# Attention rewritten: steps that run 22 behind their maxima, paired maxima, the maxima's pieces on GpSimd

**Trace summary.** The page is one execution under the profiler, slowest core; times in us unless marked ns, Lnnn a source line. Parts: engine busy times, 40 slices in busy tenths (PEclk is TensorE's granted clock), DMA queues, the critical chain, the costliest instruction groups (busy, mean ns, idle before and its releaser), DMA issues. The chain is left out here.

```text
span 3267.9 us, 42926 instructions
## 1 busy us (share of the span) xinstructions
PE 2563.5 (78%) x12543; PEld 1378.2 (42%) x12543; DVE 1938.9 (59%) x4351; ACT 1305.9 (40%) x2332; POOL 48.7 (1%) x69
## 2 busy tenths in 40 slices
PE   3188459995989758999999999995368787758796
PEld 1133236663557422334334333323235554445564
DVE  6859944444122448888878877824834469972323
ACT  2134323332331440566656656672135554412212
POOL 0000000000000002000000000000000000000000
PEclk7599779997999875899999999997689998969989
DMA  2100010000000132010111011001000000000000
GB/s 82 55 0 0 0 39 14 13 13 13 1 0 1 39 117 77 11 31 21 31 31 30 22 31 38 4 2 34 0 1 1 1 1 1 1 30 0 26 0 26
DMA packets 70599, 68.16 MB, mean 21 GB/s; under 512 B 12689, under 2 KB 68241, under 8 KB 70417
## 3 DMA queue, kind: packets, MB, share of 16 engines
q1 hardware_dynamic: 70416, 65.93, 6.8%
HBM read 48.72 MB, written 16.78 MB: 20 GB/s over the span
## 5 line engine op out<-in xcount | busy, mean ns | idle before, releaser
L1332 DVE TENSOR_REDUCE att_mx<-att_MX 128x1 f32<-128x512 f32 (+3 forms) x1280 | 706.8, 605 | 140.1 <-DVEq L1330 134.2
L1315 ACT ACTIVATE att_Pr<-att_ST 128x1024 f32<-128x1024 f32 (+3 forms) x640 | 550.8, 894 | 334.3 <-ACTq L1314 331.9
L1227 PE MATMUL att_MX<-att_K,att_Q 96*128 96x512 bf16 (+3 forms) x1280 | 469.5, 370 | 53.8 <-PEq L1224 49.9
L1196 PE MATMUL att_ST<-att_Q,att_K 99*128 99x512 bf16 (+3 forms) x1280 | 435.3, 353 | 16.1 <-PEq L1268 14.5
L1210 PE MATMUL att_OV<-att_Pr,att_Vg 128*32 128x512 f32 (+3 forms) x2560 | 301.1, 542 | 0.1
L1196 PEld LDWEIGHTS att_ST<-att_Q,att_K 99*128 99x128 bf16 x1280 | 122.4, 98 | 283.7 <-issue 232.7
L1227 PEld LDWEIGHTS att_MX<-att_K,att_Q 96*128 96x128 bf16 x1280 | 126.6, 99 | 226.2 <-issue 177.9
L712 PE MATMUL cmx_pF<-cmx_xm,cmw_Wfk 128*128 128x512 f32 x256 | 129.3, 653 | 22.5 <-PEq L710 22.5
L922 PE MATMUL ffn_pF<-ffn_fT,ffn_w1T 128*128 128x512 f32 x256 | 117.7, 616 | 17.3 <-PEq L920 17.3
L721 PE MATMUL cmx_pO<-cmw_Wfv,cmx_kf 128*128 128x256 f32 x512 | 114.6, 380 | 7.2 <-PEq L719 7.2
L1230 PE MATMUL att_MX<-att_above,identb 128*128 128x128 bf16 x512 | 119.5, 234 | 0.0
(11 more groups left out here) (331 smaller groups left out, 4049.9 us busy)
## 6 DMA issues: line engine op xcount, KB each, us to landing
qk_pieces<-qkv_piece SPq DMA_DIRECT2D x48, 256.0 KB, 2.8
att_Q<-qk_pieces SPq DMA_DIRECT2D x192, 64.0 KB, 2.2
att_K<-qk_pieces SPq DMA_DIRECT2D x192, 64.0 KB, 2.2
nrm_xin<-in_x SPq DMA_DIRECT2D x8, 512.0 KB, 3.8
cmx_xin<-in_x SPq DMA_DIRECT2D x8, 512.0 KB, 3.8
out<-x SPq DMA_DIRECT2D x8, 512.0 KB, 2.9
nrm_wmod<-in_L_wmod SPq DMA_DIRECT2D x2, 1536.0 KB, 10.0
ffw_w<-in_w SPq DMA_DIRECT2D x2, 1024.0 KB, 6.9
```

Source lines behind the costliest of these rows:

```text
L1196: mm = pe.matmul(ST[:, e % 2, hh, r0:], K[0:ROWS, eg[1], n // CT, h, n % CT * P:(n % CT + 1) * P], Q[0:ROWS, eg[1], c, h, r0:], start=True ...
L1227: mm = pe.matmul(bank[:, 0:cols], Q[0:KQ, mxg[1], c, h, rr * P:(rr + 1) * P], K[0:KQ, mxg[1], w, h, 0:cols], start=True, stop=not last)
L1315: act.activation(Pr[:, e % 4, :, r0:], ST[:, e % 2, :, r0:], ACT.Exp).then_inc(p_ready, 1)
L1332: return dve.tensor_reduce(mx[:, c % 2, h * CT + rr, w:w + 1], MX[:, (u[0] - 1) % 3, 0:cols], AX.X, ALU.max)
```

**Starting point.**

| | us |
|---|---|
| median of the runs | 3268.66 |
| span of the profiled execution | 3267.9 |
| TensorE (PE) busy | 2563.5 |
| VectorE (DVE) busy | 1938.9 |
| ScalarE (ACT) busy | 1305.9 |
| GpSimd (POOL) busy | 48.7 |
| att maxima, reductions (L1332) | 706.8 |
| att exponentials (L1315) | 550.8 |
| att maxima, matmuls (L1227) | 469.5 |
| att scores, matmuls (L1196) | 435.3 |
| att PV, matmuls (L1210) | 301.1 |

**Task.**

```
def proj(w, bias):
    y = x @ w + bias
    return y.reshape(b, t, H, HD).transpose(0, 2, 1, 3)
q = proj(wq, bq)
k = proj(wk, bk)
v = proj(wv, bv)
scale = 1.0 / np.sqrt(HD).astype(np.float32)
scores = jnp.einsum('bhqd,bhkd->bhqk', q, k) * scale
mask = jnp.triu(jnp.full((t, t), NEG, jnp.float32), k=1)
attn = jax.nn.softmax(scores + mask, axis=-1)
out = jnp.einsum('bhqk,bhkd->bhqd', attn, v)
out = out.transpose(0, 2, 1, 3).reshape(b, t, d)
```

**Change tried.** Maxima and scores no longer lie a whole group apart: the steps of scores follow 22 steps behind the steps of maxima, over the groups' borders, so there are 22 steps with maxima alone, 298 with both and 22 with scores alone, and then what is left of the last PV and its output. Maxima use three products of pieces (48 rows) rather than six; two heads lie on rows 0 to 47 and 64 to 111 and are reduced by one instruction over 1024 columns. Both pairs are issued ahead of a step's scores, then their masks. PSUM has three banks of scores (one head each), four of maxima (two pairs) and one of PV. The exponential takes one head at a time. The negated maxima are split into pieces on GpSimd. Rows of q and k that the layout needs filled are set ahead of the first load, and the loads wait for that. q and k are stored by twice as many transfers, half as large.

```diff
+    LAG = 22
+    MAIN, REST = 3 * DA, 3 * DA
-        Pr = r.sb("Pr", [P, 4, 2, CH])
+        Pr = r.sb("Pr", [P, 2, GH, CH])
-        ST = r.ps("ST", [P, 2, 2, CH])
-        MX = r.ps("MX", [P, 3, CH])
+        ST = r.ps("ST", [P, 3, CH])
+        MX = r.ps("MX", [P, 2, 2, CH])
...
+        def st_bank(x):
+            return 1 if x == HEADS - 1 else x % 3
+
+        def exps_before(x, first):
+            if first and x < 3:
+                return 0
+            return {HEADS - 1: 2, 0: 0, 1: 2, 2: 0}.get(x, 1)
...
+            def maxima(c, n):
+                rr, w = n % CT, c - n // CT
+                last = n // CT == 0
+                cols = (rr + 1) * P if last else CH
...
+                for p in range(2):
+                    pe.wait_ge(mx_free, 1)
+                    pe.sem_inc(mx_free, -1)
+                    for half in range(2):
+                        k = slice(64 * half, 64 * half + MAIN)
+                        mm = pe.matmul(MX[:, (u[0] + p) % 2, half, 0:cols],
+                                       Q[k, mxg[1], c, 2 * half + p, rr * P:(rr + 1) * P],
+                                       K[k, mxg[1], w, 2 * half + p, 0:cols], start=True, stop=not last)
+                    if not last:
+                        mm.then_inc(mx_done, 1)
+                if last:
+                    for p in range(2):
+                        for half in range(2):
+                            mm = pe.matmul(MX[:, (u[0] + p) % 2, half, cols - P:cols], identb[:], above[:],
+                                           start=False, stop=True)
+                        mm.then_inc(mx_done, 1)
+                u[0] += 2
+
+            def scores_t(eg, e, h):
+                c, n = STEPS[e]
+                x = GH * e + h
+                need = exps_before(x, first and eg is mxg)
+                if need:
+                    pe.wait_ge(p_ready, need)
+                    pe.sem_inc(p_ready, -need)
                 r0 = (n - CT * c) * P if n >= CT * c else 0
+                rows = MAIN + 3 + REST if h < 2 else 64 + MAIN + 3
+                bank = ST[:, st_bank(x)]
+                mm = pe.matmul(bank[:, r0:], K[0:rows, eg[1], n // CT, h, n % CT * P:(n % CT + 1) * P],
+                               Q[0:rows, eg[1], c, h, r0:], start=True, stop=(n < CT * c))
...
+            for j in range(NS if mxg is not None else LAG + 2):
+                eg, e = now_at(j, mxg, old)
+                if mxg is not None:
+                    maxima(*STEPS[j])
                 if eg is not None:
...
+                    for h in range(GH):
+                        scores_t(eg, e, h)
+                eg, e = before_at(j, mxg, old)
+                if eg is not None:
...
+                    pv(eg, e)
...
+                for h in range(GH):
+                    act.wait_ge(st_done, 1)
+                    act.sem_inc(st_done, -1)
+                    act.activation(Pr[:, e % 2, h, r0:], ST[:, st_bank(GH * e + h), r0:], ACT.Exp).then_inc(p_ready, 1)
...
+                return dve.tensor_reduce(mx[:, c % 2, :, p, rr, w], MX[:, (u[0] - 1) % 2, :, 0:cols], AX.X, ALU.max)
...
             def _(sp):
+                sp.wait_ge(filled, 4)
                 for a in range(2):
...
             def _(pool):
+                pool.memset(K[96:P, :, :, 2:4], 1.0).then_inc(filled, 1)
+                pool.memset(K[0:DA, :, :, 2:4], 0.0).then_inc(filled, 1)
+                pool.drain()
```

More of the change, by code:

```diff
@@ L970 @@
 GH = 4
[L971 to L973 removed]
+STORES = 16 * 3 * 2 * KD
 def phase_qkv(kit, S, early):
@@ L1037, in step @@
                     if now:
-                        act.wait_ge(stored[now[1]], 96)
-                        act.sem_inc(stored[now[1]], -96)
+                        act.wait_ge(stored[now[1]], STORES)
+                        act.sem_inc(stored[now[1]], -STORES)
                         split(now[1], 0)
@@ L1137, in phase_attention @@
     ident, identb, V, qk = S["ident"], S["identb"], S["V"], S["qk"]
+    STEPS = [(c, n) for c in range(NC)[::-1] for n in range(CT * (c + 1))]
+    NS = len(STEPS)
+    LAG = 22
+    MAIN, REST = 3 * DA, 3 * DA
+    ENDS = {c: max(j for j, s in enumerate(STEPS) if s[0] == c) for c in range(NC)}
+    MAX_TURN = {(ENDS[c] + 2) % NS: c for c in range(NC)}
+    OUT_TURN = {(ENDS[c] + LAG + 2) % NS: c for c in range(NC)}
+    HEADS = NS * GH
+    MR = 3 * 2 * CT
+    N2 = 2 * B
     with Room(nc, "att") as r:
@@ L1164, in load @@
-        def load(sp, i, a, c):
[L1166 to L1182, removed]
+        LOADS = 16 * 12
@@ new lines, in st_bank @@
+        def st_bank(x):
[4 more added lines that the diff above has]
+            return {HEADS - 1: 2, 0: 0, 1: 2, 2: 0}.get(x, 1)
+        def load(sp, i, a, c):
+            for t, m, pair, single in ((Q, 0, 0, 0), (K, 1, 1, 2)):
+                for half in range(2):
+                    src = qk[m, bass.ds(i, 1), GH * a + 2 * half:GH * a + 2 * half + 2, :, :, c * CH:(c + 1) * CH]
+                    main, rest = 64 * half, DA if half else MAIN + 3
+                    for at, n, k in ((main, pair, 2), (main + 2 * DA, single, 1), (rest, 0, 3)):
+                        sp.dma_start(t[at:at + DA * k, a, c, 2 * half:2 * half + 2],
+                                     src[:, :, n:n + k].rearrange("a h n d t -> (n d) (a h) t")).then_inc(in_q[a][c], 16)
@@ L1183, in sp_group, with max_rows, renew @@
+        def max_rows(sp, a, c):
+            sp.wait_ge(mrow_ready, 1)
+            sp.sem_inc(mrow_ready, -1)
+            for half in range(2):
+                at = 64 * half + MAIN
+                sp.dma_start(Q[at:at + 3, a, c, 2 * half:2 * half + 2].rearrange("n h (r p) -> n (h r) p", p=P),
+                             mrow[half * MR:(half + 1) * MR, c]).then_inc(m_in[c], 16)
+        def sp_group(sp, g, old, fresh):
+            def renew(c):
+                if fresh is not None:
                     sp.wait_ge(qk_free, 1)
@@ L1184, in sp_group @@
                     sp.sem_inc(qk_free, -1)
[L1185 to L1193, removed]
+                    load(sp, fresh[0], fresh[1], c)
+            renew(3)
+            if old is not None:
+                max_rows(sp, old[1], 0)
+            renew(2)
+            max_rows(sp, g[1], 3)
+            renew(1)
+            renew(0)
@@ new lines, in sp_group, with now_at, before_at, turns_at @@
+            max_rows(sp, g[1], 2)
+            max_rows(sp, g[1], 1)
+        def now_at(j, mxg, old):
+            return (mxg, j - LAG) if j >= LAG else (old, NS + j - LAG)
+        def before_at(j, mxg, old):
+            return (mxg, j - LAG - 1) if j > LAG else (old, NS + j - LAG - 1)
+        def turns_at(j, mxg, old):
+            t_max = t_out = None
+            if j in MAX_TURN and (old if MAX_TURN[j] == 0 else mxg) is not None:
+                t_max = MAX_TURN[j]
+            if j in OUT_TURN and (mxg if OUT_TURN[j] == NC - 1 else old) is not None:
+                t_out = OUT_TURN[j]
+            return t_max, t_out
@@ new lines, in pe_group @@
+        def pe_group(pe, mxg, old, first=False):
+            def maxima(c, n):
+                rr, w = n % CT, c - n // CT
+                last = n // CT == 0
+                cols = (rr + 1) * P if last else CH
+                if rr == 0 and c == NC - 1:
+                    pe.wait_ge(in_q[mxg[1]][w], LOADS)
+                    pe.sem_inc(in_q[mxg[1]][w], -LOADS)
+                for p in range(2):
+                    pe.wait_ge(mx_free, 1)
+                    pe.sem_inc(mx_free, -1)
+                    for half in range(2):
+                        k = slice(64 * half, 64 * half + MAIN)
[6 more added lines that the diff above has]
+                    for p in range(2):
+                        for half in range(2):
+                            mm = pe.matmul(MX[:, (u[0] + p) % 2, half, cols - P:cols], identb[:], above[:],
[9 more added lines that the diff above has]
+                    pe.sem_inc(p_ready, -need)
@@ L1198, in scores_t, with pv @@
                 if n >= CT * c:
[L1199 to L1205, removed]
+                    mm = pe.matmul(bank[:, r0:r0 + P], identb[:], below[:], start=False, stop=True)
+                mm.then_inc(st_done, 1)
+            def pv(eg, e):
+                c, n = STEPS[e]
+                if n == 0 and not (first and e == 0 and eg is mxg):
@@ L1209, in pv @@
                 for h in range(GH):
-                    mm = pe.matmul(OV[32 * h:32 * h + 32, r0:], Vg[:, a, n, h], Pr[:, (e + h // 2) % 4, h % 2, r0:],
+                    mm = pe.matmul(OV[32 * h:32 * h + 32, r0:], Vg[:, eg[1], n, h], Pr[:, e % 2, h, r0:],
                                    start=(n == 0), stop=(n == CT * c + CT - 1), tile_position=(0, 32 * h),
@@ L1214, in pv @@
                     mm.then_inc(ov_done, 1)
[L1216 to L1231, removed]
             def turn_max():
@@ L1244, in turn_out @@
                 pe.sem_inc(mx_free, -1)
+                for j in range(CT):
```

(219 more changed lines are left out.)

55 lines of the change are left out of this document (17 added, 38 removed).

**Effect.** New time over old: 1.0534, so slower.

The changed kernel takes 3442.61 us (median of four runs, 3437.41 to 3451.75) against 3269.29 us before: a ratio of 1.0534, 95% interval 1.0516 to 1.0552. The profiled execution spans 3435.7 us against 3267.9 us, 167.8 us more.

What follows compares the result with a forecast made beforehand. TensorE's order was taken to bound attention, the common step of maxima and scores deciding. Terms: +39 and +54 (common steps), +14 (fills), less 87 (one-sided stretches): +20 us, giving 3288 us, range 3200 to 3355.

Steps and rivals of the forecast that it cites:

- the common stretch: Steps running maxima and scores together: 280 x (2.98 - 2.84) = +39 us, plus 18 added steps x 2.98 = +54 us.
- the two one-sided stretches: Steps of maxima alone or scores alone: 18 and 16 to 18 fewer, 39 and about 48 us, 87 us less.
- the later start of attention: Loads ahead of attention wait for two GpSimd fills of 8192 elements: about +14 us.
- what bounds a full step: TensorE's order in attention: 0.5 us maxima, 1.3 to the fourth score, 1.3 to the next step, 3.1 us.
- The wait that I named: With three banks for four heads, the fourth score waits for the first head's exponential: 0.51 + 0.60 + 0.2 us.
- the 0.2 us for handing the bank back: Return of a score bank after its exponential, estimated from the last stretch's step, 97/40 = 2.43 us, less exponentials and handover.
- The wait was not hidden: Rival: fourth score's wait mostly hidden, mean step about 2.65 us, time about 3190 us; no chance of its own given.
- the pairs do not run one after the other: Rival: paired maxima matmuls run in sequence, step gains 0.4 us, time passes 3390 us; no chance of its own given.
- the mean step: Average common step of maxima and scores in the changed kernel: about 2.98 us, against 3.1 for a full one.
- narrow diagonal steps: Attention steps with shorter exponentials and waits, said to bring the mean from 3.1 to about 2.98 us.
- the base: Common steps of the kernel before: 280 between the one-sided stretches, 795 us, 2.84 us each.
- the fills: Two GpSimd fills of 8192 elements that the loads wait for at the start: about 14 us.

**Why the prediction was wrong.**

I forecast 3288 us, with a range to 3355, and the kernel took 3442.61. The direction was right and the size was not. Every part of the sum missed to the same side: the common stretch, where maxima and scores run together (39 + 54 = 93 us more forecast, 162.3 measured), the two one-sided stretches with maxima or scores alone (87 us less, 61.5 measured) and the later start of attention (14 us, 63.7 measured).

**The main cause.** A common step (maxima of four heads, then scores of four heads) takes 3.29 us instead of 2.92, which over 298 steps is 110 us of the 167.8 by which the profiled kernel is longer. All maxima of a step stand ahead of its scores in TensorE's order, so TensorE has nothing to issue while the fourth score waits for the first head's exponential, and where a turned output or turned maxima (transposes that borrow a bank of the maxima) hold one of the two pairs of banks, all scores wait behind the second pair of maxima. In the common stretch these two waits come to 112.5 and 53.9 us, against some 23 us of waits before. With the second pair and its masks moved behind the third score they fell to 18.4 and 15.5 us, and the kernel took 3315.61 us, 127.0 less. With that order the attention as a whole, from the first maximum to the last output, takes 976.0 us against 995.3 before. These 19.3 us are the longer overlap's: the one-sided stretches take 107.6 instead of 177.2 us, and the 18 added common steps cost 50.3. A common step takes 2.91 us there against 2.92 before, so the step as a whole gains nothing from the paired maxima and the wide reductions even then. What keeps that kernel 44 us above the one before lies ahead of attention, in stores and fills.

**Right: what bounds a full step.** I put it at 0.5 us of maxima, 1.3 to the fourth score and 1.3 to the next step, 3.1 us; the trace has 0.54, 1.26 and 1.30, together 3.10. The wait that I named is the one: with head 0's exponential cut to 128 columns the kernel took 3362.02 us, with head 3's cut as much 3436.8. One part of it was luck: the 0.2 us for handing the bank back came from a last stretch of 97 us, which is really 87.1 and would have left next to nothing; exponential and hand-back together take 0.74 us where I had 0.8. Two rivals of this step can be closed. The wait was not hidden, which I had given a time near 3190; and the pairs do not run one after the other, since four matmuls of 512 columns take 0.54 us where four took 0.87.

**Wrong: the mean step.** I let narrow diagonal steps bring 3.1 down to a mean of 2.98 us; the mean is 3.29. Over 298 steps that is 92 us, in two parts. The wait of the second pair, nearly all of it behind a turned output or turned maxima, 0.18 us a step on average (53.9 us over 298), was not in the sum at all: I had read the second pair as 0.22 us of matmul and not asked whose bank it takes when something turned has used one. And the 0.12 us that I took off for narrow steps did not come: without that wait the mean is still 3.11. Steps with narrow scores are shorter, 2.96 us on average against 3.52 for the rest, but turned outputs and the masks of maxima add as much elsewhere. The kernel before already shows no such discount, with a full step of 2.90 us, from the row here to the first score of the next step at 1702.52, and a mean of 2.92:

```profile
1699.62 0.39 PE L1196 MATMUL att_ST<-att_Q,att_K 99*128 99x512 bf16 x1
```

**Wrong: the base.** I took 795 us for the 280 common steps before, 2.84 us each, from the borders of two windows that I had chosen by eye. The first score starts at 1321.7 us and the last maximum at 2139.8, so the stretch is 818.1 us and a step 2.92. This hid 23 us of the error in the mean step. The one-sided stretches gave back 61.5 us where I counted 87: on the true borders, 18 of 40 steps of each would be 80, and the 22 steps of maxima alone are slower than before, 2.45 us each (54.0 us) against 2.25 (90.1 us for 40).

**Wrong: stores left out.** The sum had no term for the stores of q and k, which the diff showed as twice as many transfers into another order. The projection waits for them at each half-step. In the kernel before, halving them alone cost 12.7 us, halving with the new order 48.7. In the changed kernel they are some 43 of the 63.7 us by which the first maximum comes later.

**Too small: the fills.** I put the wait of the loads at 14 us; it is 20.0, because a cast on VectorE stood for 6.96 us beside GpSimd's first fill and held VectorE's own fills back. With the cast behind them the loads began after 13.9 us.

Together, from the profiled spans: 162.3 - 61.5 + 63.7 + 3.3 (what follows attention) = 167.8 us.

**What to carry to other kernels.**

When one engine issues in order for two consumers, lay the other consumer's work into the place where it would wait: here a pair of maxima with its masks, moved behind three scores, was worth 127 us. Where a buffer ring is shared by a rare third user, follow the turn after it, not only the common one. Take the borders of a stretch from its events, not by eye. And a new order in device memory, chosen for the reader, has to be priced at the writer too.

**What the runs showed of the hardware.**

**Stores by the shape of their destination.** Stores of equal size and equal runs of 1 KB kept the DMA engines 0.66 busy at 221 GB/s into rows of 128 partitions, and 0.43 busy at 129 GB/s into 8 heads of 16 rows with a gap between heads. The Trainium skill, page "DMA: Bandwidth & Descriptors", section "Why a DMA increments its semaphore by 16 and not by 1", says that a transfer is spread over the largest number of engines, up to 16, that divides the slowest dimension of both sides. By that, 8 heads would leave half of the engines unused, and the trace agrees: over the last stores, with nothing else running, the share is 0.49 in the changed kernel and 0.74 with the stores halved in the old order.

```profile
1245.30:1260.00 14.70, 0.00 (x0) 0.00 (x0) 2.10 (x1) 0.00 (x0) 0.00 (x0) 0.50 0.49 164
```

```profile
1214.00:1225.00 11.00, 0.00 (x0) 0.00 (x0) 2.17 (x1) 0.00 (x0) 0.00 (x0) 0.50 0.74 247
```

The packets of these two traces say the same. The last 24 stores are 3072 packets of 1 KB in both, but with 192 packets of 4 bytes, 8 a store, in the new order, and 384, 16 a store, in the old one; and the number of packets under way at once is most often 8 in the one and 16 in the other.

**A cast beside GpSimd's fill.** The cast of a 128 x 128 identity from f32 to bf16 took 6.96 us and ended 0.08 us after GpSimd's fill of 6.92 us that had begun 0.04 us before it. In the kernel before it took 0.38 us, in the run with the cast behind VectorE's fills 1.01 us, and each time it ended 0.08 us after a fill of GpSimd that had begun earlier; no run shows it alone. VectorE's fill took 6.88 us beside GpSimd's both times. The Trainium skill, page "SBUF — State Buffer", section "SBUF: two separate sides", says that VectorE in a two-port mode and GpSimd hold a shared pair of ports for a whole instruction, and that the other stands until it is free. The trace agrees for the cast; which mode the cast ran in, no run here shows.

**Row tiles.** Two matmuls of 48 rows, on rows 0 and 64, ran side by side: four of 512 columns in 0.54 us with the change of layout included.
